# Products of constants in the TensorE's waits of the first phase of a graph network

## The chip, the cores and the metric

One core of a Trainium2 chip runs the whole network in one launch. The metric is the device time of that launch in microseconds. TensorE has two clock levels, 1.2 and 2.4 GHz; the profile gives the granted clock as a share of the higher one.

## The reference

Sixteen graphs of 512 nodes with 128 channels, all in float32, pass through eight residual layers:

```python
x = x + gat(layernorm(x), adj)          # attention over the graph's edges
x = x + mamba2(layernorm(x))            # projection, causal convolution, scan in chunks of 128, gate, output
x = x + gcn(layernorm(x), adj)
x = x + top1_experts(layernorm(x))      # 32 small experts
x = x + gru_with_convolutions(layernorm(x))
x = x + attention_and_top2_experts(layernorm(x))
x = x + graph_conv(layernorm(x), adj)
x = x + top2_experts(layernorm(x))
```

What matters here is mamba2, of which the code's steps are these: `zxbcdt = x @ W_in`; a causal convolution of four taps over the nodes and a silu; `dt = softplus(dt + dt_bias)`; cumulative sums of `dt * A` within chunks; `Y_diag = C B^T * exp(segsum) * xdt`; the states of the chunks and their scan; `Y_off`; the gate `Y * silu(z)`; a norm; `out @ W_lin`.

## The kernel before

`first_phase` runs the first five layers and the sixth's attention and routing for all 16 graphs. Later phases run the routed experts and the last two layers; the change doesn't touch them.

**Two lanes.** The graphs alternate between two sets of buffers, `u = g % U` with `U = 2`, so two graphs are at work at any time, half a graph's work apart. Each set has its tiles in SBUF and one PSUM tensor `PS[u]` of four banks (`PS[u][:, bank, :]`, 512 float32 columns each). With both sets, all eight banks are in use.

**An order written out by hand.** Each layer has a generator for each engine (`mamba_tensor`, `mamba_scalar`, `mamba_vector`, `mamba_gpsimd` and so on), which stops at a `yield` before each step. The table `START` holds for each engine when each step of a graph is due, in a planner's units; graph `g` is shifted by `APART * g`, and `two_graphs` sorts the steps of all graphs by `g * APART + start` and writes the instructions down in this order. The engines then run through their own queues strictly in the order written, each waiting on semaphores (`wait_ge`) at the head of its queue. START has one entry for each yield.

**The steps of mamba on TensorE** (lines of the profile). L533 transposes the normed input (`turn`); L676 and L679 project it, and the last of L679 signals `m_projected`. VectorE adds the bias to dt (L843) and takes its negative absolute value (L846), which signals `m_dt_abs` and is the last reader of bank 3. VectorE then runs the convolution (L820, L827), ScalarE the tanh, VectorE the silu (L859), which signals `m_silu`. TensorE transposes the result (L686, L690), sums (L694), transposes the sums (L699) and multiplies B and C (L701, `m_cb`). L714 spreads the cumulative sums over the partitions for c = 0 to 3 (`m_rows`). L720 makes the states, L731 `Y_diag`, L738 `Y_off`, L746 the gate's projection z (`m_z`), L755 transposes the gated result and L762 makes the output (`m_out`), which VectorE's L941 adds to x.

**Steps of other layers in the same stretches.** L996 and L1002 are gcn's products and L1039 to L1067 those of the top-1 experts: L1047 transposes the choice (`e1_hot_turned`), VectorE copies it (L1096, L1097), L1058 and L1057 make the hidden layer. L1135 is the GRU layer's convolution, L1161 to L1163 its gates and L1168 the transposes of its result (`g_new_tok`), after which VectorE adds it to x (L1254). Of attention, L533 transposes what VectorE's L1535 scaled, L1434 projects q and k, and for each tile of 128 rows L1454 and L1456 make scores, L1561 on VectorE takes maxima, L1463 transposes the shares and L1472 multiplies them with v; VectorE's L1574 copies the outcome. L522 on VectorE applies a norm.

A product or transpose of float32 stands as two instructions in the rows, one of bfloat16 as one. `ident_h` and `ones_h` are bfloat16 tiles of 128 x 128 in SBUF, written once at the start.

Of the kernel before, what the change touches and what calls it, by code (L numbers as in the profile page):

```python
# [28 lines left out]
P = 128  # L29
N = 512  # L30
T = N // P
# [60 lines left out]
def build_network(nc, d, out):  # L92
# [6 lines left out]
    with ExitStack() as ctx:  # L99
        def sb(name, shape, dt=F32):  # L100
            return ctx.enter_context(nc.sbuf_tensor(name, shape, dt))

        S = Semaphores(ctx, nc)
# [3 lines left out]
        ident_h = sb("ident_h", [P, P], BF16)  # L107
# [81 lines left out]
        ones_h = sb("ones_h", [P, P], BF16)  # L189
# [39 lines left out]
        PS = [ctx.enter_context(nc.psum_tensor(f"PS{u}", [P, 4, N], F32)) for u in range(U)]  # L229
# [23 lines left out]
        def cols(t):  # L253
            return slice(P * t, P * (t + 1))
# [241 lines left out]
        def at(g, k=0, per=1):  # L496

            return per * g + k + 1
# [5 lines left out]
        def of_lane(g, stages, stage):  # L504

            return len(stages) * (g // U) + stages.index(stage) + 1
# [24 lines left out]
        def turn(pe, stage, g, src):  # L531
            for t in range(T):
                mm = nc.tensor.transpose(PS[g % U][:, 0, cols(t)], src[:, t, :], ident[:])  # L533
            mm.then_inc(S[f"turned{g % U}"], 1)

        def turned_out(act, stage, g, dst, scale=None):
# [4 lines left out]
                ins = nc.scalar.activation(dst, PS[g % U][:, 0, :], ACT.Copy, scale=scale)  # L541
            ins.then_inc(S[f"chan{g % U}"], 1)

        def gat_turn_bank(it):
            return 1 + it % 3

# [61 lines left out]
        def gat_vector(dve, ch, g):  # L608
# [23 lines left out]
            for it in (0, 2):  # L632
                yield
                dve.wait_ge(S["gat_p_turned"], at(g, it, T))
                nc.vector.tensor_copy(work[u][:, 4 + it, :], PS[u][:, gat_turn_bank(it), :]).then_inc(S["gat_pT_dve"], 1)
# [30 lines left out]
        def mamba_tensor(pe, g):  # L666
            u = g % U
# [10 lines left out]
            for c in range(T):  # L678
                mm = nc.tensor.matmul(PS[u][:, 3, 4 * c:4 * c + 4], xT[u][:, cols(c)], m_in[:, 640:644],  # L679
                                      start=True, stop=True)  # L680
            mm.then_inc(S["m_projected"], 1)
            yield
            pe.wait_ge(S["m_silu"], at(g))
            for c in range(T):
                for i in range(2):
# [14 lines left out]
            for c in range(T):  # L700
                mm = nc.tensor.matmul(PS[u][:, 0, cols(c)], work[u][0:DST, 8, cols(c)], work[u][0:DST, 9, cols(c)],  # L701
                                      start=True, stop=True)
            mm.then_inc(S["m_cb"], 1)
            for half in range(2):
                for c in (2 * half, 2 * half + 1):
                    yield
                    if c == 0:
                        pe.wait_ge(S["m_cum_parts"], at(g))
                        pe.wait_ge(S["m_b_tok"], at(g))
                    if c >= 2:  # L710
                        pe.wait_ge(S["m_diff"], at(g, c - 2, T))
                    for h in range(NHM):
                        k = NHM * c + h
                        mm = nc.tensor.matmul(PS[u][:, 2 + c % 2, cols(h)], part_rows[:, k:k + 1].to_broadcast([PARTS, P]),  # L714
                                              m_parts[u][:], start=True, stop=True)
                    mm.then_inc(S["m_rows"], 1)
            yield
            pe.wait_ge(S["m_xdd"], at(g))
            for c in range(T - 1):
# [23 lines left out]
            for t in range(T):  # L743
                if t == 2:
                    yield
                mm = nc.tensor.matmul(PS[u][:, t // 2, 256 * (t % 2):256 * (t % 2 + 1)], xT[u][:, cols(t)],  # L746
                                      m_in[:, 0:256], start=True, stop=True)
            mm.then_inc(S["m_z"], 1)
            yield
            pe.wait_ge(S["m_gated"], at(g))  # L750
            for i in range(2):
# [8 lines left out]
            for t in range(T):  # L760
                for i in range(2):
                    mm = nc.tensor.matmul(PS[u][:, 0, cols(t)], work[u][:, i, cols(t)], m_wol[:, i, :],  # L762
                                          start=(i == 0), stop=(i == 1))
            mm.then_inc(S["m_out"], 1)

        def mamba_scalar(act, g):
            u = g % U
# [260 lines left out]
        def not_chosen(u):  # L1028
            return work[u][0:E1, 9, 0:N // 2].bitcast(BF16)

        def top1_tensor(pe, g):
            u = g % U
            yield
            pe.wait_ge(S[f"normed{u}"], of_lane(g, NORMS, "top1"))
            turn(pe, "top1", g, xh[u])
            yield
            pe.wait_ge(S[f"chan{u}"], of_lane(g, TURNS, "top1"))
            for t in range(T):
                mm = nc.tensor.matmul(PS[u][:, 1, E1 * t:E1 * (t + 1)], xT[u][:, cols(t)], e1_router[:], start=True, stop=True)  # L1039
            mm.then_inc(S["e1_logits"], 1)  # L1040
            for q in range(2):
                yield
                nc.tensor.matmul(PS[u][:, 3 * q, :], e1_w1[:, q, :], xT[u][:], start=True, stop=False)
            yield
            pe.wait_ge(S["e1_hot"], at(g))
            for t in range(T):
                mm = nc.tensor.transpose(PS[u][0:E1, 2, cols(t)], oh[u][:, t, :], ident[:])  # L1047
            mm.then_inc(S["e1_hot_turned"], 1)
            for q in range(G1):
                yield  # L1050
                if q == 0:
                    pe.wait_ge(S["e1_not_chosen"], at(g))
                if q >= 2:
                    pe.wait_ge(S["e1_hidden"], at(g, q - 2, G1))
                b = 3 * (q % 2)
                if q >= 2:
                    nc.tensor.matmul(PS[u][:, b, :], e1_w1[:, q, :], xT[u][:], start=True, stop=False)  # L1057
                nc.tensor.matmul(PS[u][:, b, :], pick[:, q, :], not_chosen(u), start=False, stop=True)\  # L1058
                    .then_inc(S["e1_up"], 1)
            yield  # L1060
            pe.wait_ge(S["e1_hidden"], at(g, G1 - 1, G1))
            for t in range(T):
                if t > 0:
                    yield
                nc.tensor.matmul(PS[u][:, 1, cols(t)], work[u][0:E1, 8, cols(t)], e1_b2[:], start=True, stop=False)
                for q in range(G1):
                    mm = nc.tensor.matmul(PS[u][:, 1, cols(t)], work[u][:, q, cols(t)], e1_w2[:, q, :],  # L1067
                                          start=False, stop=(q == G1 - 1))
            mm.then_inc(S["e1_out"], 1)
# [991 lines left out]
        def back_steps(name, engine, ch, g):  # L2061
# [4 lines left out]
            if name == "vector":  # L2066
# [1 line left out]
            return gru_gpsimd(engine, ch, g), attn_gpsimd(engine, g)  # L2068

        START = {  # L2070
            "tensor": [60, 75, 93, 165, 174, 185, 198, 202, 367, 376, 385, 491, 522, 531, 539, 548, 705, 719, 724, 741,
# [5 lines left out]
            "scalar": [67, 98, 133, 154, 163, 174, 187, 238, 245, 498, 564, 568, 583, 653, 673, 728, 874, 885, 919, 1074,  # L2077
# [224 lines left out]
```

## Time and profile before

| | us |
|---|---|
| median of three runs | 4492.7 |
| lowest and highest | 4488.48, 4495.0 |
| profiled execution | 4503.05 |
| its span, first to last instruction | 4501.2 |
| its mean granted TensorE clock | 0.792 |

| engine | busy us | share of the span |
|---|---|---|
| PE (TensorE matmul) | 2900.3 | 64% |
| PEld (weight load) | 1975.9 | 44% |
| DVE (VectorE) | 2106.3 | 47% |
| POOL (GpSimd) | 1309.8 | 29% |
| ACT (ScalarE) | 1225.3 | 27% |

The engines work beside each other, so shares don't add up, and an engine's idle time costs something only where the work that ends last waits for it. The page gives the granted clock over the span in 40 slices of 112.5 us each; 10 tenths is 2.4 GHz and 5 tenths 1.2 GHz. The first phase is slices 1 to 26, up to about 2900 us.

### The profile page before, as it was taken

The page shows a single profiled execution, that of the slowest core. Times are in us where ns is not written, and L with a number is a line of the kernel's source. Part 1 is how long each engine was busy: PE and PEld are TensorE (multiplying, and loading weights), DVE is VectorE, ACT ScalarE, POOL GpSimd, SP SyncE. Part 2 cuts the span into 40 slices and gives each one's busy share as a digit, 9 for nine tenths or more (in the row PEclk, how much of TensorE's full clock was granted, in tenths as well). Part 3 has the DMA queues.
Part 4 walks back from the last instruction along what each step waited for, and adds up shares of the span by engine and source line. Part 5 has one row for each costly group of instructions (what it writes and reads, how often), then busy time and mean ns, then how long its engine had stood idle before and what let it go on. Part 6 is the DMA issues. An engine that isn't in the chain of part 4 may idle for free. (4 is left out here: it accounts for less than half of the span.)

```text
span 4501.2 us, 49612 instructions
## 1 busy us (share of the span) xinstructions
PE 2900.3 (64%) x15606; PEld 1975.9 (44%) x15607; DVE 2106.3 (47%) x6483; ACT 1225.3 (27%) x3075; POOL 1309.8 (29%) x1336
## 2 busy tenths in 40 slices
PE   2777877778778778678678678378853333298200
PEld 2445554555545455455455455256642222166100
DVE  4354454554554554554554553334435555343343
ACT  1223233233233233333333332133420000044100
POOL 2112232231231331331331330200026666500455
PEclk8778788889889789789789788589986665599655
DMA  3000000000000000000000000011112322422235
GB/s 113 10 10 28 6 24 24 10 24 24 10 24 24 10 24 24 10 24 24 10 24 24 10 15 3 13 45 52 51 55 75 99 92 95 93 67 76 66 85 66
DMA packets 203222, 176.05 MB, mean 39 GB/s; under 512 B 25249, under 2 KB 167276, under 8 KB 202380
## 3 DMA queue, kind: packets, MB, share of 16 engines
q1 hardware_dynamic: 143437, 115.73, 8.2%
q0 software_dynamic: 19264, 39.49, 4.0%
q10 hardware_dynamic: 40320, 18.37, 1.4%
q8 instruction: 99, 1.62, 0.1%
q14 instruction: 102, 0.84, 0.1%
HBM read 118.84 MB, written 54.66 MB: 39 GB/s over the span
## 5 line engine op out<-in xcount | busy, mean ns | idle before, releaser
L1372 POOL DMA_INDIRECT work<-moe_out,rows x224 | 217.0, 969 | 754.1 <-DVEq L1378 688.0
L529 POOL TENSOR_TENSOR rstd<-var,minus_half 128x4 f32<-128x4 f32 x96 | 110.7, 1153 | 1089.7 <-DVE var L516 1088.1
L1342 POOL DMA_INDIRECT moe_in<-sent,sent_to x272 | 299.2, 1100 | 146.6 <-issue 119.7
L1909 PE MATMUL PS<-experts,work 128*128 x832 | 290.2, 459 | 0.0
L1463 PE MATMUL PS<-work 128*128 128x128 f32 x1280 | 210.5, 332 | 59.7 <-POOL work L1615 59.7
L1463 PEld LDWEIGHTS PS<-work 128*128 128x128 f32 x1280 | 196.6, 241 | 80.7 <-POOL work L1615 67.9
L1927 PE MATMUL PS<-experts,work 128*128 (+1 forms) x1392 | 212.0, 283 | 0.3
L1514 ACT ACTIVATE work<-PS,sm 128x128 f32<-128x128 f32 (+3 forms) x256 | 131.5, 527 | 212.4 <-DVE sm L1562 212.4
L1615 POOL TENSOR_TENSOR work<-ident,sm 128x256 f32<-128x256 f32 x128 | 77.6, 612 | 368.7 <-DVE sm L1568 368.6
L465 PE MATMUL PS<-ident,work 128*128 128x128 f32 x64 | 13.7, 352 | 265.5 <-DVE work L1663 265.5
L1927 PEld LDWEIGHTS PS<-experts,work 128*128 128x128 f32 (+1 forms) x1392 | 178.2, 192 | 3.9 <-issue 1.0
L1986 DVE SCALAR_TENSOR_TENSOR work<-work,PS 128x341 f32<-128x341 f32 x136 | 69.6, 512 | 213.3 <-ACT work L1978 213.3
L1909 PEld LDWEIGHTS PS<-experts,work 128*128 128x128 f32 x832 | 142.7, 199 | 41.2 <-issue 6.6
L1902 PE MATMUL PS<-ident,work 128*128 128x128 f32 x192 | 58.4, 304 | 157.9 <-DMA work<-moe_in 156.8
L1918 PE MATMUL PS<-ident,work 128*128 128x128 f32 (+1 forms) x696 | 130.0, 285 | 21.1 <-DVE work L1971 10.4
L1561 DVE TENSOR_REDUCE sm<-PS 128x2 f32<-128x256 f32 (+3 forms) x128 | 105.1, 821 | 78.5 <-PE PS L1456 78.5
L539 ACT ACTIVATE xT<-PS 128x512 f32<-128x512 f32 x64 | 38.5, 601 | 374.3 <-PE PS L533 374.3
L1078 ACT ACTIVATE work<-PS,e_b 128x512 f32<-128x512 f32 x128 | 86.2, 686 | 193.4 <-PE PS L1058 193.4
L953 POOL TENSOR_TENSOR work<-work 128x509 f32<-128x509 f32 (+2 forms) x48 | 54.9, 1145 | 268.6 <-ACT work L780 266.1
L1571 DVE COPY work<-PS 128x256 f32<-128x256 f32 (+1 forms) x64 | 52.8, 825 | 170.7 <-PE PS L1463 168.9
L1230 DVE TENSOR_TENSOR work<-work,adjT 128x512 f32<-128x512 f32 x64 | 44.3, 692 | 187.8 <-ACT work L1197 187.8
L522 DVE TENSOR_SCALAR xh<-x,mv,rstd 128x128 f32<-128x128 f32 x384 | 106.9, 343 | 53.3 <-POOL rstd L529 53.3
(416 smaller groups left out, 7447.2 us busy)
## 6 DMA issues: line engine op xcount, KB each, us to landing
adjT<-in_adj_t_dram SPq DMA_DIRECT2D x32, 1024.0 KB, 5.8
adjT<-in_adj_dram SPq DMA_DIRECT2D x16, 1024.0 KB
work<-moe_in SPq DMA_DIRECT2D x192, 64.0 KB, 1.9
moe_out<-work ACTq DMA_DIRECT2D x192, 64.0 KB, 1.5
carry_x<-x SPq DMA_DIRECT2D x32, 256.0 KB, 2.3
x<-carry_x SPq DMA_DIRECT2D x24, 256.0 KB, 4.0
adjT<-moe_in SPq DMA_DIRECT2D x88, 64.0 KB, 1.9
moe_out<-adjT ACTq DMA_DIRECT2D x88, 64.0 KB, 1.5
```

Of the source, the lines that this page charges most:

```text
L522: ins = nc.vector.tensor_scalar(xh[u][:, t, :], x[u][:, t, :], mv[u][:, t, 0:1], rstd[u][:, t:t + 1], ALU.subtract, ALU.mult)
L529: nc.gpsimd.tensor_tensor(rstd[u][:], var[u][:], minus_half[:], ALU.pow).then_inc(S[f"rstd{u}"], 1)
L1078: nc.scalar.activation(work[u][:, q, :], PS[u][:, 3 * (q % 2), :], ACT.Relu, bias=e1_b1[:, q:q + 1])\
L1342: nc.gpsimd.indirect_dma_start(out=moe_in, out_offset=bass.IndirectOffsetOnAxis(ap=sent_to[u][:, t, k:k + 1], axis=0), in_=sent[u][:, t, : ...
L1372: nc.gpsimd.indirect_dma_start(out=work[u][:, 9 + 2 * s + k, cols(t)], out_offset=None, in_=moe_out[0:P * TILES(n)], in_offset=bass.Indire ...
L1463: mm = nc.tensor.matmul(PS[u][:, h, cols(s)], work[u][:, 7 + h, cols(s)], shares(u)[:, h, :], start=True, stop=True)
L1514: ins = nc.scalar.activation(work[u][:, 7 + h, 0:w], PS[u][:, h, 0:w], ACT.Exp, scale=HDA ** -0.5, bias=sm[u][:, 1 + t, h:h + 1], accum_ou ...
L1561: ch.link(nc.vector.tensor_reduce(sm[u][:, 5, pair], PS[u][:, pair, 0:w], AX.X, ALU.max))
L1615: nc.gpsimd.tensor_tensor(shares(u, q), ident[:].unsqueeze(1).to_broadcast([P, 2, P]), sm[u][:, 6, 2 * q:2 * q + 2].unsqueeze(2).to_broadc ...
L1909: mm = nc.tensor.matmul(PS[j % 2][:, 1 + b, 0:hidden], work[j % 2][:, 3, cols((j // 2) % 2)], w(expert[j]), start=True, stop=True)
L1918: mm = nc.tensor.transpose(PS[j % 2][0:w, 3, cols(f)], work[j % 2][:, 8 + (j // 2) % 2, P * f:P * f + w], ident[:])
L1927: mm = nc.tensor.matmul(PS[j % 2][:, 3, 3 * P:4 * P], work[j % 2][0:w, 10 + (j // 2) % 2, cols(f)], down(expert[j], f, w), start=(f == 0 a ...
```

## The change

A helper issues `count` products of two constants, `ident_h` as weights and `ones_h` spread over 512 columns, into one bank. Nothing reads what they write. Seven calls are added, 67 products per graph: 10 and 22 in two new steps of `mamba_tensor` between the projection and the transposes, behind a new wait for `m_dt_abs`; 5 behind L701; 6 behind the L714 of c = 1; 10 behind L746; 10 behind L762; 4 behind L1047. START gets two entries more for TensorE, 575 and 640; the others keep their values.

```diff
+        def keep_clock(u, bank, count):
+            for _ in range(count):
+                nc.tensor.matmul(PS[u][:, bank, :].rearrange("p (a b) -> p a b", a=T), ident_h[:],
+                                 ones_h[:].unsqueeze(1).to_broadcast([P, T, P]), start=True, stop=True)
...
             mm.then_inc(S["m_projected"], 1)
             yield
+            pe.wait_ge(S["m_dt_abs"], at(g))
+            keep_clock(u, 3, 10)
+            yield
+            keep_clock(u, 3, 22)
+            yield
             pe.wait_ge(S["m_silu"], at(g))
...
             mm.then_inc(S["m_cb"], 1)
+            keep_clock(u, 3, 5)
             for half in range(2):
...
                     mm.then_inc(S["m_rows"], 1)
+                    if c == 1:
+                        keep_clock(u, 1, 6)
             yield
             pe.wait_ge(S["m_xdd"], at(g))
...
             mm.then_inc(S["m_z"], 1)
+            keep_clock(u, 2, 10)
             yield
             pe.wait_ge(S["m_gated"], at(g))
...
             mm.then_inc(S["m_out"], 1)
+            keep_clock(u, 1, 10)
...
             mm.then_inc(S["e1_hot_turned"], 1)
+            keep_clock(u, 1, 4)
...
         START = {
-            "tensor": [60, 75, 93, 165, 174, 185, 198, 202, 367, 376, 385, 491, 522, 531, 539, 548, 705, 719, 724, 741,
...
+            "tensor": [60, 75, 93, 165, 174, 185, 198, 202, 367, 376, 385, 491, 522, 531, 539, 548, 575, 640, 705, 719,
+                       724, 741, 810, 812, 826, 837, 904, 931, 947, 956, 965, 981, 1046, 1064, 1115, 1120, 1155, 1253,
...
```

## Rows read from the trace of the kernel before

**Rows 1.** The page: TensorE's busy time, and its granted clock in 40 slices
```profile
PE 2900.3 (64%) x15606; PEld 1975.9 (44%) x15607; DVE 2106.3 (47%) x6483; ACT 1225.3 (27%) x3075; POOL 1309.8 (29%) x1336
...
PEclk8778788889889789789789788589986665599655
```

**Rows 2.** Table of stretches, one graph's period each, with the columns' names first
```profile
core 0: us, PE busy (x) PEld busy (x) DVE busy (x) ACT busy (x) POOL busy (x), PEclk, DMA share, GB/s
254.00:431.50 177.50, 138.68 (x708) 93.99 (x708) 87.19 (x249) 56.83 (x129) 36.06 (x38) 0.80 0.05 16
...
609.00:779.60 170.60, 130.59 (x708) 87.02 (x708) 87.09 (x249) 56.71 (x128) 45.74 (x46) 0.85 0.06 19
...
2486.30:2656.90 170.60, 130.62 (x708) 87.04 (x708) 87.07 (x249) 56.69 (x128) 45.74 (x46) 0.85 0.04 13
```

**Rows 3.** The same table, one period cut where the clock changes: the half-speed stretches
```profile
1080.00:1083.41 3.41, 3.37 (x14) 3.27 (x15) 1.13 (x3) 3.35 (x6) 0.00 (x0) 0.50 0.78 291
...
1120.96:1144.85 23.89, 13.62 (x38) 8.39 (x39) 16.22 (x39) 7.00 (x16) 17.29 (x15) 0.50 0.06 22
...
1151.68:1158.51 6.83, 4.97 (x14) 3.07 (x14) 6.58 (x10) 3.22 (x7) 3.42 (x4) 0.50 0.00 0
...
1178.99:1182.40 3.41, 3.41 (x18) 3.41 (x17) 0.56 (x1) 1.69 (x5) 0.44 (x1) 0.50 0.00 0
...
1189.23:1196.05 6.82, 3.94 (x5) 1.85 (x6) 2.99 (x10) 2.79 (x8) 1.22 (x2) 0.50 0.01 2
...
1209.71:1213.12 3.41, 3.41 (x6) 1.10 (x6) 2.00 (x16) 0.00 (x0) 1.02 (x1) 0.50 0.37 102
...
1216.54:1219.95 3.41, 3.41 (x5) 0.60 (x3) 0.00 (x0) 1.33 (x3) 0.00 (x0) 0.50 0.00 0
```

**Rows 4.** Timeline of TensorE: start, us, line, operation, shapes, count, idle time before
```profile
1093.98 4.49 PE L1135 MATMUL PS<-g_low,g_c_high 128*128 128x512 f32 x17
...
1113.60 2.74 PE L676 MATMUL PS<-xT,m_in 128*128 128x512 f32 x6
1116.18 0.95 PE L679 MATMUL PS<-m_in,xT 128*128 128x4 f32 x8
1121.10 1.12 PE L1168 MATMUL PS<-ident,work 128*128 128x128 f32 x4 [3.97 <-DVE work L1250]
1130.46 1.97 PE L686 MATMUL PS<-ident,work 128*128 128x128 f32 x8 [8.24 <-DVE work L859]
...
1135.00 2.07 PE L701 MATMUL PS<-work 64*128 64x128 f32 x8
1137.01 1.11 PE L533 MATMUL PS<-ident,work 128*128 128x128 f32 x4
1138.90 6.64 PE L1434 MATMUL PS<-work,a_qk 128*128 128x512 f32 x8 [0.78 <-ACT work L541]
...
1148.65 0.40 PE L714 MATMUL PS<-m_parts,part_rows 96*128 96x128 bf16 x4 [1.83 <-DVE work L897]
```

**Rows 5.** Timeline of VectorE in the same stretch
```profile
1117.38 0.17 DVE L846 SCALAR_TENSOR_TENSOR sm<-sm 128x16 f32<-128x16 f32 x1
...
1135.45 0.69 DVE L1535 TENSOR_TENSOR work<-xh,den 128x512 f32<-128x512 f32 x1 [1.66 <-POOL den L1596]
```

**Rows 6.** Timeline of TensorE around m_z and m_out
```profile
1173.22 1.08 PE L746 MATMUL PS<-m_in,xT 128*128 128x256 f32 x4
1178.08 1.15 PE L755 MATMUL PS<-ident,work 128*128 128x128 f32 x8 [3.78 <-DVE work L931]
...
1183.33 1.95 PE L762 MATMUL PS<-m_wol,work 128*128 128x128 f32 x16
1185.20 0.86 PE L1472 MATMUL PS<-work 128*32 128x128 f32 x24
...
1192.11 5.64 PE L996 MATMUL PS<-adjT,xh 128*128 128x512 f32 x8 [3.87 <-DVE xh L522]
```

**Rows 7.** Timeline of VectorE behind m_out
```profile
1186.43 0.28 DVE L1574 COPY work<-PS 128x128 f32<-128x128 f32 x1
```

**Rows 8.** Timeline of TensorE around e1_hot_turned
```profile
1214.92 0.60 PE L1058 MATMUL PS<-work,pick 32*128 32x512 bf16 x2 [1.37 <-DVE work L1097]
```

10 rows, old and new, of the table START are left out of this document.

## Prediction

> **What bounds the kernel now.** I read the page first. TensorE is busy 64% of the span and has the most work, and its granted clock is between half and full in nearly every slice of the first phase [rows 1]. The first phase runs from 60 to about 2900 us, and only it is changed. A table of stretches, cut where the pattern of instructions repeats, shows one graph per period: two periods of 177.5 us with a mean clock of 0.80, then twelve of 170.6 to 170.7 us with 0.85, of which the first and the last stand in the rows [rows 2]. All of them hold 708 matmul instructions and 87 us of VectorE. So equal work took 6.9 us longer where the clock was lower: the clock is on the path. TensorE is busy 130.6 of the 170.6 us, VectorE 87.
>
> The next table cuts one period where the clock changes [rows 3]. There are seven stretches at half speed (0.50 of 2.4 GHz, so 1.2 GHz), 51.2 us together, with 3.37 + 13.62 + 4.97 + 3.41 + 3.94 + 3.41 + 3.41 = 36.1 us of TensorE work in them. If all of it ran at 2.4 GHz, up to half, 18 us a period, would go. The timelines say which of this is on the path and what came before each fall. The longest fall follows two waits of TensorE, 3.97 us before L1168 and 8.24 us before L686, both ended by VectorE [rows 4]; the others I treat follow idle times of 3.78 us (before L755), of 3.87 us (before L996, fallen already while it lasted) and of 1.37 us (before L1058) [rows 6, 8]. After the longest fall the clock was still low through L686 to L533, with pauses between them, and rose only inside L1434, after 6 us of work without a pause [rows 3, 4].
>
> **What one added product costs.** It streams 512 bfloat16 columns: 512/2.4 GHz = 0.213 us, 0.427 us at 1.2 GHz. The nearest row of products of 512 columns is L1135, 17 in 4.49 us, 0.264 us each [rows 4]; that is the upper end, as its weights are float32. I take 0.213, since the weights here are bfloat16 and always the same. The Trainium skill (TensorE: Matmul & The Clock Gate, "Back-to-back issue gap") gives about 131 ns for a product of 512 columns in a sustained stream of loads and matmuls. By that estimate 22 products would fill 2.9 us instead of 4.7 and hold the clock less well; no row here shows so short a one.
>
> 67 products are 14.3 us a graph, against 40 us in which TensorE is idle per period. What counts is where they stand.
>
> **Part A: 10 and 22 products in the convolution's wait.** The 10 wait for m_dt_abs (L846, done at 1117.55) and run in the idle time before L1168: 2.1 us of 3.97 [rows 4, 5]. The new wait has only L1168 queued behind it, which can't start before 1121.10. The 22 stand between L1168 and L686: 4.7 us of 8.24. Both cost nothing on the path, since L1168 and L686 wait for VectorE. At 1.2 GHz the 22 would take 9.4 us and hold L686 up by 1.1 us. What remains idle is about 1.4 us and then, from 1126.5 to 1130.46, about 4.0 us. That last is as long as the 3.97 us in which the clock fell before. So I expect it to stay up through the 32 products and to fall again about when L686 starts. L686 to L701 then run mostly at 1.2 GHz as now; about 1 us may be won at their head.
>
> **Part B: 5 products behind L701.** Here there is no idle time: L533 starts at 1137.01, as L701 ends, and its data is there at 1136.14 (L1535) [rows 4, 5]. At 1.2 GHz the 5 take 2.1 us on the path, through L533 and its eviction to L1434. But they close up the work: L701, the 5 and L533 are then 5 us without a pause, before L1434, which brings the rise forward. L1434 ran 5.9 us at 1.2 GHz (1138.90 to 1144.85) [rows 3, 4]. The same kind of product takes 2.74/6 = 0.46 us at 2.4 GHz (L676) against 6.64/8 = 0.83. Risen ahead of L1434, that is 3.0 us won at least, as the eight then take some 3.6 us. With about 1.0 us won at the head and 2.1 us lost, the end of L1434 comes about 1.9 us earlier. Bounds for A and B together: +2.1 us (nothing rises earlier) and -4.3 us (the clock never falls: L533 starts at 1136.2, when its data comes, L1434 1.3 us earlier, and takes 3.0 us less). I take -2.0, as the middle of the two outcomes nearest to the rows.
>
> **Part C: 6 products behind the second group of row sums.** They take 1.3 us of the 1.83 us before the next L714 [rows 4]: cost 0. The stretch at 1.2 GHz that follows at 1151.68 holds L1463 and L720, while VectorE and ScalarE carry the path to L731: I book 0 for it. If the products come at 1.2 GHz, +0.7 us.
>
> **Part D: 10 products behind m_z.** 2.1 us of the 3.78 us before L755, which waits for VectorE's L931 [rows 6]: cost 0, 0.5 us at 1.2 GHz. 1.65 us stay idle, much less than any lone wait that went with a fall. The stretch at 1178.99, filled with 3.41 us of work on the path (L755, L1463, L762), should go: -1.7 us [rows 3].
>
> **Part E: 10 products behind m_out.** L762 ends at 1185.28, and L1472 of the other graph followed without a pause. It now comes 2.1 us later. VectorE's L1574, which starts at 1186.43, reads it, and behind L1574 are queued the statistics of the next norm, the reductions L1561 and the scaling that releases L996. L1472 ended at 1186.06, so 0.4 us is slack: +1.75 us on the path, every graph [rows 6, 7]. The 3.87 us before L996 are VectorE's and only move, so the fall ahead of L996 (3.94 us of work, the stretch at 1189.23) stays. Nothing is won here. Bounds: +3.9 us when low, 0 if L996's half would be won after all (3.94/2 = 2.0).
>
> **Part F: 4 products behind e1_hot_turned.** 0.85 us of the 1.37 us before L1058 [rows 8]; cost 0, 0.35 us at 1.2 GHz. Half a microsecond stays idle, and the stretch at 1216.54, 3.41 us of work, should go: -1.5 us [rows 3].
>
> The fall at 1209.71 and that at 1080.00 get no product near them and stay.
>
> **The sum.** -2.0 + 0 - 1.7 + 1.75 - 1.5 = -3.45 us a period, times 15 periods of the 16 graphs = -52 us. The two periods of 177.5 us show that the same instructions can fall into a worse pattern of the clock [rows 2]. Products in the waits of parts C and D stand just where a period can go wrong; I let both come down to the others: 2 x 6.9 = -14 us. Together -66 us. The profiled execution took 4503.05 us, 4501.2 of them its span, and lies 10 us above the median of 4492.7. 4503 - 66 = 4437; against the median it is 4427. Because the 10 us are unexplained and may be part of the 14, I forecast 4435.
>
> A cross check: 177.5 us at 0.80 has 71 us at half clock, 170.6 at 0.85 has 51 us. 20 us less at half clock gave 6.9 us, 0.34 us per us. Parts A, B, D and F would take away about 10 + 6 + 3.4 + 3.4 = 23 us of it, but the first 10 hold hardly any work: 13 x 0.34 = 4.4 us, less the 1.75 of part E, gives -2.7 us. The same size.
>
> **Rivals.**
> 1. *The clock never falls in the convolution's wait.* For it: only 4.0 us are left, in which L1168 and the products lie close before. With products at 0.264 us it is 2.8 us. Against: the fall in 3.97 us and the one in 3.87 us. Then -4.3 - 1.7 - 1.5 + 1.75 = -5.75 us, 15 times, and the 14: 4493 - 100 = 4393. If E also saves L996 it reaches 4370.
> 2. *Slower: the products of B and E stand on the path, and the falls only move.* Five products at 1.2 GHz ahead of L533 and ten ahead of L1472 are 2.1 + 1.75 = 3.9 us a graph. It decides when the rise after L686 comes no earlier and when what D and F win (3.2 us) is lost again in another place of the period, as a fall hits L731 or L1057 instead; the two forms of the period in [rows 2] show that such moves happen. All of it: 15 x 3.9 = +58, 4551. With half of D and F kept, +2.3 x 15 = +34, 4527.
> 3. *Nothing much.* Twelve periods of one length mean that the period holds to a pattern. If B and E eat what A, D and F give, it stays at 170.6 and the time between 4480 and 4500.
> 4. *It doesn't do what it says:* products of ones with an identity might not count as work for the clock. Against it, nothing in the trace treats products apart by their data. The cost is then that of rival 2; it has its chance within that.
>
> The Trainium skill (same page, "Part 4: PE-mode transpose") says that transposes don't count as work in the same way. L686 and L533 are transposes, and the low clock through them agrees [rows 4]. By that rule part B's 5 products would be surrounded by little that counts, and the time would tend to rival 2.
>
> **Chances.** Forecast 0.47; rival 1 0.16; rival 2 with 4 0.24; rival 3 0.13. Within 0.2% (9 us) is about what a measurement of this kernel can tell from no change. Faster by more takes the first two and 0.02 of rival 3: 0.65; same 0.11; slower 0.24. The range reaches from 4375, which leaves out only the far end of rival 1, to 4525, which leaves out the upper half of rival 2: 0.17 outside. The forecast's own range is 4400 to 4470.
>
> **What would show it.** After: periods near 167 us in the table of stretches, with a mean clock near 0.9; no half-speed stretch at L755 and at L1057; L1168 at full speed. The wait before L686 still about 4 us long and the clock low behind it, but high from the start of L1434. L1472 starts 2.1 us behind L762's end, L1574 1.75 us later than now. Wrong are part A if the clock stays up through L686, part B if L1434 still starts low, parts D and F if falls come up elsewhere. The whole is wrong if the period grows.

## The result, and the profile after

The changed kernel takes 4535.8 us against 4492.7, a ratio of 1.0097 with the 95% interval 1.0079 to 1.0114: slower by 1%, where 4435 and faster were forecast, and outside the range, which ended at 4525. The profiled execution has a span of 4533.1 us, 31.9 more than the 4501.2 of before.

The page of the changed kernel, TensorE's busy time and its clock, against [rows 1]:

```profile
PE 3130.0 (69%) x16678; PEld 2082.7 (46%) x16679; DVE 2108.7 (47%) x6483; ACT 1225.2 (27%) x3075; POOL 1310.0 (29%) x1336
...
PEclk9889889889889889889889898689986655599655
```

The clock was granted more often than before, yet the kernel is slower. The table of stretches of the changed kernel, one graph's period each, against [rows 2] (length, busy time by engine, then the clock):

```profile
240.60:414.60 174.00, 145.94 (x776) 94.38 (x775) 87.31 (x248) 56.78 (x127) 35.85 (x38) 0.88 0.05 16
...
1110.90:1285.00 174.10, 146.55 (x776) 94.86 (x775) 87.34 (x248) 56.79 (x127) 45.75 (x46) 0.87 0.06 19
...
2329.50:2503.60 174.10, 146.55 (x777) 94.89 (x776) 87.34 (x248) 56.78 (x127) 45.75 (x46) 0.87 0.06 19
```

All periods now last 174.0 to 174.1 us. The first two are 3.5 us shorter than the 177.5 of before, the next twelve 3.4 us longer than 170.7: -7 + 41 = +34. The first of them starts 5.9 us earlier (its projection at 240.56 us, before at 246.47), which makes +28 of the 31.9.

The half-speed stretches of one period, against [rows 3]:

```profile
1128.47:1142.12 13.65, 11.76 (x34) 6.48 (x33) 5.49 (x14) 1.99 (x3) 7.97 (x8) 0.50 0.08 34
...
1148.95:1172.84 23.89, 20.64 (x85) 16.04 (x86) 13.13 (x22) 6.78 (x21) 7.30 (x10) 0.50 0.00 1
1196.74:1200.15 3.41, 3.41 (x5) 1.35 (x4) 0.12 (x1) 0.00 (x0) 0.88 (x2) 0.50 0.00 0
1213.80:1217.22 3.42, 3.42 (x8) 1.35 (x7) 1.79 (x16) 0.00 (x0) 1.02 (x1) 0.50 0.42 121
```

There are four and not seven, 44.4 us and not 51.2. But TensorE's work in them is 11.76 + 20.64 + 3.41 + 3.42 = 39.2 us, where it was 36.1. The long one, of 23.9 us, no longer lies over the convolution's wait, where TensorE worked for 13.6 us of it, but over Y_diag and Y_off, where it works for 20.6. The timeline of TensorE in the same period follows, against [rows 4]. The lines have moved: L681, L696, L711, L725, L744 and L751 are the former L676, L686, L701, L714, L731 (Y_diag) and L738 (Y_off); L759, L769 and L776 the former L746, L755 and L762; L1011, L1184, L1450, L1479 and L1488 the former L996, L1168, L1434, L1463 and L1472. L546 are the added products.

```profile
1110.91 2.74 PE L681 MATMUL PS<-xT,m_in 128*128 128x512 f32 x6
...
1114.92 2.33 PE L546 MATMUL PS<-ones_h,ident_h 128*128 128x512 bf16 x10 [0.48 <-DVE sm L861]
1118.40 0.66 PE L1184 MATMUL PS<-ident,work 128*128 128x128 f32 x4 [1.16 <-DVE work L1266]
1118.90 4.91 PE L546 MATMUL PS<-ones_h,ident_h 128*128 128x512 bf16 x22
1127.78 1.36 PE L696 MATMUL PS<-ident,work 128*128 128x128 f32 x8 [3.97 <-DVE work L874]
...
1133.73 2.32 PE L546 MATMUL PS<-ones_h,ident_h 128*128 128x512 bf16 x5
1135.84 1.06 PE L533 MATMUL PS<-ident,work 128*128 128x128 f32 x4
1137.67 5.89 PE L1450 MATMUL PS<-work,a_qk 128*128 128x512 f32 x8 [0.78 <-ACT work L541]
...
1144.24 0.61 PE L725 MATMUL PS<-m_parts,part_rows 96*128 96x128 bf16 x8
...
1150.86 1.22 PE L1479 MATMUL PS<-work 128*128 128x128 f32 x4 [2.45 <-POOL work L1631]
...
1157.98 1.97 PE L744 MATMUL PS<-work 128*128 128x64 f32 x8 [0.64 <-DVE work L930]
...
1161.45 5.33 PE L744 MATMUL PS<-work 128*128 128x64 f32 x24
1166.71 3.78 PE L751 MATMUL PS<-work 64*128 64x256 f32 x8
1170.42 3.19 PE L1479 MATMUL PS<-work 128*128 128x128 f32 x16
...
1178.04 2.32 PE L546 MATMUL PS<-ones_h,ident_h 128*128 128x512 bf16 x10
1181.97 1.10 PE L769 MATMUL PS<-ident,work 128*128 128x128 f32 x8 [1.62 <-DVE work L946]
...
1185.59 1.95 PE L776 MATMUL PS<-m_wol,work 128*128 128x128 f32 x16
1187.38 2.32 PE L546 MATMUL PS<-ones_h,ident_h 128*128 128x512 bf16 x10
1189.63 0.86 PE L1488 MATMUL PS<-work 128*32 128x128 f32 x24
...
1196.24 5.40 PE L1011 MATMUL PS<-adjT,xh 128*128 128x512 f32 x8 [3.86 <-DVE xh L522]
```

The last 24 instructions of Y_diag take 5.33 us. The table of the period from one landmark's start to the next says where the 3.4 us come from:

| from, to | before | after | difference |
|---|---|---|---|
| projection L681 to L725 (parts A, B) | 32.62 | 33.33 | +0.7 |
| L725 to Y_off L751 (part C, Y_diag) | 18.43 | 22.47 | +4.0 |
| L751 to the gate's projection L759 | 6.42 | 8.25 | +1.8 |
| L759 to L769 (the wait of part D) | 7.01 | 7.01 | 0 |
| L769 to L776 (part D's gain) | 5.25 | 3.62 | -1.6 |
| L776 to L1011 (part E) | 8.78 | 10.65 | +1.9 |
| L1011 to the next L681 (part F and the rest) | 92.16 | 88.74 | -3.4 |
| period | 170.67 | 174.07 | +3.4 |

The 5.9 us of the second and third lines are what the forecast has nothing for: Y_diag and what follows it.

### The profile page after: what moved, and what is told of

It reads as the page before. It is cut to its first block and busy times, and to the rows that moved or that the text cites. A ratio compares the mean times of both kernels' runs of the same rounds, so it can differ in the third digit from the quotient of the medians.

```text
span 4533.1 us, 51756 instructions
## 1 busy us (share of the span) xinstructions
PE 3130.0 (69%) x16678; PEld 2082.7 (46%) x16679; DVE 2108.7 (47%) x6483; ACT 1225.2 (27%) x3075; POOL 1310.0 (29%) x1336
## 5 line engine op out<-in xcount | busy, mean ns | idle before, releaser
L546 PE MATMUL PS<-ones_h,ident_h 128*128 128x512 bf16 x1072 | 268.1, 399 | 7.6 <-DVE sm L861 7.6
L1479 PE MATMUL PS<-work 128*128 128x128 f32 x1280 | 198.8, 319 | 61.1 <-POOL work L1631 61.1
L1479 PEld LDWEIGHTS PS<-work 128*128 128x128 f32 x1280 | 185.0, 228 | 85.7 <-POOL work L1631 68.7
L546 PEld LDWEIGHTS PS<-ones_h,ident_h 128*128 128x128 bf16 x1072 | 105.8, 102 | 125.4 <-issue 18.6
L465 PEld LDWEIGHTS PS<-ident,work 128*128 128x128 f32 x64 | 9.7, 179 | 270.4 <-DVE work L1679 266.2
L1934 PEld LDWEIGHTS PS<-ident,work 128*128 128x128 f32 (+1 forms) x696 | 79.2, 146 | 118.3 <-DVE work L2006 79.4
```

What stands on the lines that cost most here:

```text
L546: nc.tensor.matmul(PS[u][:, bank, :].rearrange("p (a b) -> p a b", a=T), ident_h[:], ones_h[:].unsqueeze(1).to_broadcast([P, T, P]), start ...
L1479: mm = nc.tensor.matmul(PS[u][:, h, cols(s)], work[u][:, 7 + h, cols(s)], shares(u)[:, h, :], start=True, stop=True)
L1934: mm = nc.tensor.transpose(PS[j % 2][0:w, 3, cols(f)], work[j % 2][:, 8 + (j // 2) % 2, P * f:P * f + w], ident[:])
```

## The experiments

I call the time from the first product of Y_diag to the end of its last "Y_diag's time" here. It is 4.8 us at full speed and 8.8 at half. In the kernel before it is slow (7.5 us) in the two periods of 177.5 us and 4.8 in the twelve others, in the changed kernel 8.8 in all 14. All ratios below are against the kernel before, measured again beside each group of runs (4491.7 to 4496.5 us), with 95% intervals. Periods are read from the one profiled execution of each run; the executions of one kernel differ, most in e5_df_b, from 4549.5 to 4577.0 us. Line numbers differ from run to run, as the kernels do.

**Only parts D and F** (e1_df). The helper is there too; START is that of the kernel before.

```diff
             mm.then_inc(S["m_z"], 1)
+            keep_clock(u, 2, 10)
...
             mm.then_inc(S["e1_hot_turned"], 1)
+            keep_clock(u, 1, 4)
```

> The kernel before with only the 10 products behind m_z and the 4 behind e1_hot_turned. Theory: both lie in idle time and each takes a half-speed stretch away, 1.7 and 1.5 us a period, so periods near 167.4 us in place of 170.6 and about 4493 - 48 = 4445 us. Rival (a half-speed stretch that goes in one place comes up in another): periods stay at 170.6 or grow, 4490 us or more.

Measured: 4436.3 us, 0.988 (0.985 to 0.990). The table of stretches of this run:

```profile
1415.90:1583.60 167.70, 130.54 (x726) 85.89 (x724) 88.14 (x251) 57.67 (x129) 46.43 (x47) 0.88 0.06 19
1583.60:1750.40 166.80, 129.88 (x720) 86.12 (x721) 86.17 (x248) 55.83 (x127) 45.21 (x46) 0.87 0.06 20
```

The 14 products bring 56 us, where 48 to 62 were booked for them, Y_diag is fast in all 14 periods, and the periods of 177.5 us are gone. Of the changed kernel's 67 products, the other 53 take this gain of 56 us away again and 43 us more.

**Without part E** (e2_no_e).

```diff
             mm.then_inc(S["m_out"], 1)
-            keep_clock(u, 1, 10)
```

> The changed kernel without the 10 products behind m_out. Theory: these stand on the path with 1.75 us a period, so L1488 follows L776 without a pause again and the periods fall from 174.1 to about 172, 4510 us; if the period only moves in the steps of 3.4 us seen so far (170.6, 174.1, 177.5), to 170.6, 4485 us. Rival (the long half-speed stretch over L744 and L751 is all of the loss and is there with or without them): 174.1 stays, 4535 us.

Measured: 4519.1 us, 1.0057 (1.0037 to 1.0078). The mean falls to 172.6 us, near the first theory, but no single period has that length; they come in turns of three. Table of stretches:

```profile
1453.60:1620.70 167.10, 138.02 (x767) 89.47 (x766) 87.13 (x248) 56.74 (x127) 45.70 (x46) 0.91 0.06 20
1620.70:1797.90 177.20, 148.87 (x766) 96.82 (x765) 87.29 (x248) 56.75 (x127) 45.69 (x46) 0.85 0.06 18
1797.90:1972.50 174.60, 146.27 (x767) 95.55 (x766) 87.28 (x248) 56.74 (x127) 45.69 (x46) 0.86 0.05 19
```

Y_diag's time is 4.8 us in the first of the three and 8.8 in the other two. The same instructions take 167 or 177 us; from the start of Y_diag to the gate's projection, where the clock is low or not, lie 6.9 of these 10 us.

**Only parts B and E** (e3_be).

```diff
             mm.then_inc(S["m_cb"], 1)
+            keep_clock(u, 3, 5)
...
             mm.then_inc(S["m_out"], 1)
+            keep_clock(u, 1, 10)
```

> The kernel before with only the 5 products behind m_cb and the 10 behind m_out, those with no idle time in front of the next instruction. Theory that products on the path are the loss: 1.1 to 2.1 plus 1.75 us a period, periods near 174, about 4493 + 52 = 4545 us. Rival (the loss is the half-speed stretch over L744 and L751, which comes from the other products' shift): periods near 171, 4500 us, and that stretch stays 6.8 us long.

Measured: 4613.6 us, 1.0265 (1.0244 to 1.0286). Both theories are too low. Y_diag's time is 8.8 us in all 14 periods, which are 177.5 to 184.1 us long. Timeline of this run, from one of 177.5 us:

```profile
1164.66 3.70 PE L1441 MATMUL PS<-work,a_qk 128*128 128x512 f32 x8 [0.78 <-ACT work L541]
```

Part B does here what the prediction said of it. L1441, the former L1434, is at full speed (3.70 us for 6.64) in 13 of the 14 periods, and from the projection to the spread of the sums (L714 of before) it is 31.3 us for 32.6, with the 5 products in it. Part E costs 1.9 us, for 1.75 booked. What makes the periods of 177.5 us long is the 5.8 us more from the start of Y_diag to the gate's projection.

**Part A filled to the end, no part E** (e4_fill).

```diff
-            keep_clock(u, 3, 22)
+            keep_clock(u, 3, 36)
...
             mm.then_inc(S["m_out"], 1)
-            keep_clock(u, 1, 10)
```

> The changed kernel without the 10 products behind m_out and with 36 in place of 22 in the second step of the convolution's wait, 7.7 us of it, so that under 1 us stays idle before L696. Theory: the clock stays at 2.4 GHz through L696, L711, L533 and L1450, 4 us a period gained against the changed kernel beside the 1.75; with the long stretch over L744 still there, periods near 168 to 170, 4450 to 4480 us, without it 164, 4390 us. Rival (the clock falls there for other reasons than the idle 4 us): nothing gained against the run without the 10.

Measured: 4505.6 us, 1.0032 (1.0022 to 1.0043), 13 us below the run without part E. Timeline of this run, TensorE:

```profile
1110.14 7.93 PE L546 MATMUL PS<-ones_h,ident_h 128*128 128x512 bf16 x36
1119.02 1.09 PE L696 MATMUL PS<-ident,work 128*128 128x128 f32 x8 [0.94 <-DVE work L873]
...
1122.22 0.28 PE L709 MATMUL PS<-ident,sm 128*16 128x128 f32 x1 [1.11 <-ACT work L804]
1122.43 2.07 PE L711 MATMUL PS<-work 64*128 64x128 f32 x8
```

L696 is fast now (1.09 us, in the kernel before 1.97), but L711 still takes 2.07 us. The 8 us wait is filled, and the clock falls a little later, among waits of 0.2 and 1.1 us between short pieces of work. Rival 1 of the prediction, by which it never falls there, needs more than this wait filled. Y_diag's time is 7.7 to 8.8 us in all periods.

**Parts B, E and A one at a time, on top of D and F** (e5_df_b, e6_df_e, e7_df_a). Each is the first run plus the one part's calls as in the change.

> The run with the products behind m_z and e1_hot_turned alone (periods 166.8 and 167.8 us in turn, 4436 us), plus the 5 behind m_cb. Theory that a product's place on the path is its price: at most 2.1 us a period more, 4436 + 32 = 4468 us, or less if the clock rises before the projection of q and k. Rival (they move the fall ahead of Y_diag, which then stays low through it): a half-speed stretch over 20 us at L743 and L750, about 6 us a period more, 4525 us.

> The same 4436 us run plus the 10 products behind m_out. Theory: 1.75 to 1.85 us a period more, 4436 + 27 = 4463 us. Rival (they move the falls of the next graphs into a worse pattern): over 3.4 us a period more, 4487 us or above.

> The same 4436 us run plus the 10 and 22 products in the convolution's wait, which hold nobody up. Theory that only what stands on the path costs: 4436 us or up to 1 us a period less, 4420 to 4440. Rival (they shift where the clock falls next and by that bring the long half-speed stretch over L743 and L750): 6 us a period more, 4525 us, with nothing of them on the path.

| added to D and F | us | ratio | periods with a slow Y_diag, of 14 |
|---|---|---|---|
| nothing | 4436.3 | 0.988 (0.985 to 0.990) | 0 |
| B, 5 products | 4564.9 | 1.0135 (1.0104 to 1.0166) | 13 |
| E, 10 products | 4488.1 | 0.9978 (0.9968 to 0.9988) | 1 |
| A, 32 products | 4474.4 | 0.9948 (0.9931 to 0.9965) | 5 |

The 32 of part A hold nobody up (L696's counterpart starts 16.9 us behind the projection with and without them) and cost 38 us. The 5 of part B are 2.1 us a period on the path at most, 32 us in all, and cost 129. The table of stretches of e5_df_b shows two periods with the same 729 matmul instructions, one where Y_diag came out fast and one where it didn't, and the timeline of the latter kind of period shows the slow 24 instructions (L737 is Y_diag, L744 Y_off):

```profile
415.90:582.60 166.70, 130.03 (x729) 85.88 (x728) 87.34 (x248) 56.76 (x127) 45.35 (x46) 0.88 0.06 20
582.60:760.20 177.60, 141.85 (x729) 94.20 (x728) 87.25 (x248) 56.76 (x127) 45.70 (x46) 0.81 0.05 18
```

```profile
1165.89 5.33 PE L737 MATMUL PS<-work 128*128 128x64 f32 x24
1171.15 3.78 PE L744 MATMUL PS<-work 64*128 64x256 f32 x8
```

Part E costs 52 us, 3.4 a period, twice its price, as the rival said (4487 us or more), though Y_diag is fast in all periods but one. Its 10 products take 1.9 us, about as booked. The rest is the clock's: the gate's projection is caught at half speed in nearly every period, in D and F alone in every other one, and the two half-speed stretches that follow part E's place last 6.8 us each in nearly every period, in D and F alone 6.8 in one and 3.4 in the next. Part C's 6 products were not tried by themselves; the slow Y_diag comes without them too.

**Products ahead of gcn's wait instead** (e8_df_g), on top of D and F.

```diff
         def gcn_tensor(pe, g):
             u = g % U
             yield
+            keep_clock(u, 1, 16)
             pe.wait_ge(S[f"normed{u}"], of_lane(g, NORMS, "gcn"))
```

> The same 4436 us run plus 16 products (3.4 us) written ahead of gcn's first wait, thus behind L1472 and not ahead of it, where TensorE is idle 3.9 us for VectorE. Theory: nothing is held up and the half-speed stretch in L1011 goes, up to 1.9 us a period less, 4410 us. Rival (the clock falls a little later instead): the stretch comes up in another place, 4436 us or more.

Measured: 4401.0 us, 0.9782 (0.9763 to 0.9800), 35 us below D and F. Timeline and table of stretches of this run:

```profile
811.34 3.62 PE L546 MATMUL PS<-ones_h,ident_h 128*128 128x512 bf16 x16
815.38 3.70 PE L1003 MATMUL PS<-adjT,xh 128*128 128x512 f32 x8 [0.42 <-DVE xh L522]
```

```profile
737.50:901.30 163.80, 129.75 (x739) 85.72 (x738) 87.27 (x248) 56.77 (x127) 45.94 (x46) 0.90 0.07 20
901.30:1071.20 169.90, 137.12 (x739) 92.04 (x738) 87.24 (x248) 56.76 (x127) 45.95 (x46) 0.85 0.06 19
```

Behind L1472's counterpart and not ahead of it, the products fill the wait that part E left open: L1003, the former L996, takes 3.70 us and not 5.64. Three periods of 14 have a slow Y_diag, one of them the second row. This row and the one above it are periods in succession and show how little decides: up to Y_diag they run alike, in the first the clock falls 37.29 us behind the projection's start and in the second 37.25, and only in the second does it fall again, 1.5 us into Y_diag. They last 163.9 and 169.9 us.

**Why Y_diag is slow: the waits ahead of it.** Two fillings were tried on the changed kernel, first 9 products behind the last L725 (e9_after_c3), then 9 more ahead of Y_diag's own wait (e12_waits).

```diff
                     if c == 1:
                         keep_clock(u, 1, 6)
+                    if c == 3:
+                        keep_clock(u, 1, 9)
...
+            keep_clock(u, 1, 9)
             pe.wait_ge(S["m_decays"], at(g))
```

> The changed kernel plus 9 products (1.9 us) behind the last spread of the sums, in the 2.45 us before the attention's first transposes. Theory: the fall that leaves the clock low through the whole of Y_diag comes from that wait; with it filled the 32 products of Y_diag and those between take 4.8 us again and not 8.8, and Y_off follows at full speed: 6 us a period less, about 4535 - 90 = 4445 us. Rival (the work of Y_diag itself lets the clock fall, or the fall comes from another wait): Y_diag stays at 8.8 us and the time at 4535.

Measured: 4518.7 us, 1.0043 (1.0028 to 1.0058), Y_diag's time 7.8 us in 13 of 14 periods. Timeline (L746 is Y_diag):

```profile
1150.07 1.10 PE L746 MATMUL PS<-work 128*128 128x64 f32 x8 [2.25 <-DVE work L932]
...
1152.55 5.33 PE L746 MATMUL PS<-work 128*128 128x64 f32 x24
```

The first eight instructions of Y_diag now take 1.10 us, so the fall at L1479 (the transposed shares of attention) is gone. But the work between ran faster and left a wait of 2.25 us where 0.64 stood, and the clock fell behind that one. With both filled:

> The changed kernel plus 9 products behind the last spread of the sums and 9 (1.9 us) ahead of the wait for m_decays, of which 2.25 us stand idle in the run with the first 9 alone. Theory (the clock is low in Y_diag because it fell in the waits just ahead): with both filled Y_diag takes 4.8 us in nearly all periods, the period 6 us less than 174.1, about 4450 us. Rival (Y_diag's own products of 64 columns don't keep the clock up): it falls inside Y_diag all the same, 7 to 9 us, about 4520.

Measured: 4481.2 us, 0.9965 (0.9954 to 0.9976). Timeline (L747 is Y_diag, L1453 the former L1434) and table of stretches:

```profile
1130.46 2.12 PE L546 MATMUL PS<-ones_h,ident_h 128*128 128x512 bf16 x9
1132.42 1.00 PE L747 MATMUL PS<-work 128*128 128x64 f32 x8
...
1134.23 2.84 PE L747 MATMUL PS<-work 128*128 128x64 f32 x24
...
1284.05 3.70 PE L1453 MATMUL PS<-work,a_qk 128*128 128x512 f32 x8 [0.78 <-ACT work L541]
```

```profile
1256.70:1427.30 170.60, 143.90 (x794) 91.77 (x793) 87.28 (x248) 56.64 (x127) 45.75 (x46) 0.91 0.06 19
```

Y_diag's time is 4.7 to 4.8 us in all 14 periods. 18 more products take the changed kernel 1.2% down, from slower than the kernel before to faster. From Y_diag's start to the gate's projection it is 6.0 us a period, as expected, and 1.6 us come from L1453 and what stands ahead of it, as the clock now rises before L1453. But the gain is 55 us and not the 85 expected. The second nine products are longer than the wait that they stand in: L747 starts 0.9 us after its operands are ready (L933 ends at 1302.10, L747 starts at 1303.11). The gate's projection and the scores behind Y_off (L762, L1473) are at half speed instead, 1.6 us, and another 1.6 us go from gcn's products on.

**Why Y_diag is slow: its own products** (e13_dense). The other answer is that its thin products let the clock fall; full-width products between its parts would then hold it.

```diff
+                if c < T - 1:
+                    for _ in range(5):
+                        nc.tensor.matmul(PS[u][:, 1, 256:512].rearrange("p (a b) -> p a b", a=2), ident_h[:],
+                                         ones_h[:].unsqueeze(1).to_broadcast([P, 2, P]), start=True, stop=True)
```

> The changed kernel with 5 products of 256 columns (0.5 us at full speed, 1.1 at half) behind each of the first three parts of Y_diag, 15 in all and on the path. Theory that only the waits ahead matter: nothing helps, the 1.6 to 3.2 us come on top, 4560 to 4580 us. Rival (Y_diag is thin, and work of full width in it brings the clock back or holds it): the clock rises inside Y_diag, the products pay for themselves, Y_off runs at full speed: 4500 us or less.

Measured: 4532.4 us, 1.0080 (1.0060 to 1.0100), the changed kernel's time within the intervals. With its products, Y_diag takes 6.3 us in about half of the periods, 8.4 and 11.8 in the others. In part of the periods the products pay for themselves, in the others they are slow with the rest. Neither theory is right; this way doesn't hold the clock reliably.

**On the fast kernel, and all together.** e10_dfg_c3 is e8_df_g plus 6 and 9 products behind the second and last L725; e14_dfg_waits is that plus 9 ahead of the wait for m_decays. e11_all_held is the changed kernel without part E, with 36 for 22, 9 behind the last L725 and 16 ahead of gcn's wait; e15_all_waits is that plus 9 ahead of the wait for m_decays. One of e10's four executions took 4453 us, the others 4417 to 4423.

> The 4401 us run (products behind m_z and e1_hot_turned and ahead of gcn's first wait) plus 6 behind the second and 9 behind the last spread of the sums. Theory: the three of its 15 periods in which Y_diag was slow (171.9, 169.9 and 167.7 us in place of 163.9) come down: 4401 - 15 = 4386 us. Rival (the shift makes the slow form more frequent): 4420 us or more.

> All products of the changed kernel except the 10 behind m_out, with 36 in place of 22 in the convolution's wait, 9 behind the last spread of the sums and 16 ahead of gcn's first wait. Theory: with the wait ahead of Y_diag filled, the extra products in the convolution's wait may show their gain: the clock falls later and shorter there, 1 to 2 us a period below the 163.9 us, 4370 to 4390. Rival (the 5 behind m_cb and the fall among the short waits behind L696 cost as much as is won): above 4401.

> The 4422 us run (products behind m_z, e1_hot_turned, the second and last spread of the sums, and ahead of gcn's first wait) plus 9 ahead of the wait for m_decays. Theory: the six of its 15 periods in which Y_diag was slow (7.3 to 7.6 us for 4.8, and 168 to 171 us for 164) come down, 4422 - 35 = 4387 us. Rival (thin products in Y_diag let it fall): no change, 4420.

> The 4470 us run (all waits filled but that ahead of Y_diag) plus 9 ahead of the wait for m_decays. Theory: its Y_diag at 7.7 us in 13 of 15 periods comes down to 4.8 and with Y_off the period from 170.6 to about 164, 4380 us. Rival: it stays at 170.6, 4470 us.

| run | us | ratio | slow Y_diag, of 14 |
|---|---|---|---|
| e8_df_g | 4401.0 | 0.9782 (0.9763 to 0.9800) | 3 |
| e10_dfg_c3 | 4422.0 | 0.984 (0.979 to 0.989) | 6 |
| e14_dfg_waits | 4427.9 | 0.9843 (0.9824 to 0.9863) | 0 |
| e11_all_held | 4469.9 | 0.9925 (0.9904 to 0.9947) | 13 |
| e15_all_waits | 4391.2 | 0.9762 (0.9743 to 0.9781) | 0 |

One wait left open ahead of Y_diag makes 79 us between e11 and e15. In the three runs with both waits filled (e12, e14, e15) none of 42 periods has a slow Y_diag; in the three with the same products but that wait open (e9, e10, e11) 32 of 42 have one. The slow Y_diag came from the waits ahead of it. An open wait is not enough by itself, though: in e8_df_g only 3 of 14 periods are caught. The tables of stretches, first of e11_all_held, then of e15_all_waits:

```profile
1253.20:1423.80 170.60, 148.49 (x806) 95.67 (x805) 87.35 (x248) 56.66 (x127) 47.07 (x46) 0.91 0.06 19
```

```profile
1385.10:1549.10 164.00, 142.91 (x814) 90.59 (x813) 87.22 (x248) 56.67 (x127) 47.11 (x46) 0.96 0.06 20
1549.10:1715.90 166.80, 145.76 (x814) 91.71 (x813) 87.22 (x248) 56.67 (x127) 47.12 (x46) 0.94 0.06 20
```

In e15 the nine products more hold nobody up in all periods but one, and TensorE is busy 5.6 us less. The second row of e15 is the nearest comparison: ahead of Y_diag the clock is low in it where it is in e11's 170.6 (20.42 to 30.66 us behind the projection's start, in e11's period above 20.48 to 30.72), and Y_diag takes 4.8 us and not 7.7. On e8_df_g, though, filling the same two waits, with part C's 6 products, costs 27 us, though Y_diag is fast in every period of e14: its periods are 167.2 to 167.6 us, where most of e8_df_g's are 163.9. Its last nine products start Y_diag 0.8 us later, as in e12_waits; each of its periods has a half-speed stretch at the gate's projection, of e8_df_g's eleven periods of 163.8 to 164.1 only four; and the last stretch lasts 6.8 us where e8_df_g has 3.4 or none. Which product moves the stretches was not tried. The fastest, e15_all_waits, beats both kernels, by 2.4% the one before; e8_df_g does nearly as much with 30 products a graph for its 105.

## Why the prediction was wrong

**What bounds the kernel** was right in kind: the clock is on the path, as e2_no_e shows with 167 and 177 us for the same instructions.

**What one product costs** was right. 22 take 4.91 us, and less the 0.38 us of one that is (4.91 - 0.38)/21 = 0.216 us apart, for 0.213. The Trainium skill's figure for a sustained stream, about 131 ns (TensorE: Matmul & The Clock Gate, "Back-to-back issue gap"), isn't what this trace shows; the 216 ns that it states for back-to-back products measured alone agree.

**Part A** was right as far as it went: nobody is held up, 3.97 us stay idle before L696 for the 4.0 forecast, and the clock falls as L696 runs (1128.47), as said. That nothing would follow from it was wrong: e7_df_a, where part A costs 38 us on top of D and F.

**Part B** failed. "They close up the work ... which brings the rise forward": L1450 started at 1137.67 and the clock rose at 1142.12, 4.5 us into it, 31.2 us behind the projection's start, which is where it rose before [rows 3, 4]. The 5 products cost 2.1 us; 0.6 us was won at L696's head and 0.75 in L1450, only because it began later against the same rise. A with B cost 0.7 us where -2.0 was booked. The step isn't impossible, it hangs on where the falls lie: in e3_be, in e12_waits and in the 167.1 us periods of e2_no_e the clock rose 25.7 to 27.0 us behind the projection, ahead of the former L1434, which took 3.70 us.

**Part C** is the step that turned the sign. "I book 0 for it" looked at the work under the half-speed stretch at 1151.68, which is off the path, and took the stretch's end for granted. Two more rows of the timeline of before, Y_diag's:

```profile
1159.96 1.10 PE L731 MATMUL PS<-work 128*128 128x64 f32 x8 [0.92 <-DVE work L915]
...
1161.88 2.84 PE L731 MATMUL PS<-work 128*128 128x64 f32 x24
```

The stretch ended at 1158.51 [rows 3], 1.4 us before Y_diag began. In the changed kernel the clock fell at the same point, 38.0 us behind the projection's start (1148.95 - 1110.91, before 1151.68 - 1113.60 = 38.1), and the work stood 0.7 us later. It was still low when Y_diag began, and lasted 23.9 us and not 6.8: +5.9 us a period. That 0.7 us of shift was enough to decide it is read from these rows; a shift alone was not tried, but in e8_df_g 0.04 us between two periods of one execution went with a fast and a slow Y_diag. The rows of before held the warning: two periods of 177.5 us [rows 2], which I read as a bad pattern that the products would cure. I never looked where in them the clock was low. It was low from 48.5 to 62.2 us behind the projection, in Y_diag and Y_off, and 5.2 of the 6.9 us lie between Y_diag's start and the gate's projection.

**Parts D, E and F** measure -1.6, +1.9 and, with the fall at the old 1080.00 gone too, -3.4 us, for -1.7, +1.75 and -1.5. That this fall would stay was wrong; with D and F alone it is gone as well. Part D came true, but one reason given for it was not so by the prediction's own rows: 1.65 us is not less than any lone wait that went with a fall, as 1.37 us did before L1058 [rows 8]. D and F alone give 4436 us, so the forecast of 4435 for all 67 products came near what 14 of them do. And e6_df_e puts E's 10 products at 3.4 us a period.

**The sum's form** was the deeper fault: the terms were added as if each changed its own place only. But A, B and E each alter where the clock falls in the rest of the period, and that is worth more than the term itself. The cross check by the mean clock was no check, as it doesn't ask what work lies under the low stretches: 0.85 became 0.87 and the kernel slower.

**Rival 2** was the right one, with the right mechanism ("a fall hits L731"). It had 0.24, and the range left its upper half out. Its price was B's and E's alone, 3.9 us; the measured period is +3.4, but made of +5.9 in Y_diag and Y_off, +0.7 for A and B, +1.9 for E, less 5.0 for D and F. **Rival 1** isn't to be had by filling one wait (e4_fill). **Rival 3**, a period that holds to its pattern of 170.6 us, fell with the 174.1. **Rival 4** fell: the clock stays up through the 32 products, and the last runs show what they give.

The Trainium skill's statement that transposes don't count as work in the same way (same page, "Part 4: PE-mode transpose") stays open; no run sets transposes against products in one place.

## What to carry to other kernels

Where TensorE's clock falls in short waits, filling one wait is no local change: the work behind it moves against the falls, and a later block can be caught at half speed. Look first for the block on the path which, once caught, stays slow for long (here Y_diag with Y_off), and fill the waits ahead of it together, with the one that opens as the work between gets faster, but with no more products than the wait holds. Put them where the next instruction in the queue has to wait anyway, not where it is ready. Even so the gain has to be measured for each kernel: the same fillings took 55 us off the changed kernel and added 27 us to e8_df_g. Judge by TensorE's work under the low stretches and by the spread of the periods, not by the mean clock.

## What was not expected of the hardware

In the changed kernel the clock stayed at 1.2 GHz from 1157.98 to 1172.84, 15 us in which TensorE had no pause (Y_diag's products of 64 columns, scores, Y_off), though it rose 4.5 us after the start of L1450's products of 512 columns. And equal instructions ran in periods of unequal length, up to a regular turn of 167.1, 177.2 and 174.6 us, each decided by where the clock fell; in e8_df_g 0.04 us in the place of a fall went with a period 6 us longer.
